# Five transposes of an attention layer moved from TensorE to DVE squares and device memory, in a pipeline four rows deep

**Trace summary.** The page is one execution under the profiler, slowest core; times in us unless marked ns, Lnnn a source line. Parts: engine busy times, 40 slices in busy tenths (PEclk is TensorE's granted clock), DMA queues, the critical chain, the costliest instruction groups (busy, mean ns, idle before and its releaser), DMA issues.

```text
span 2299.3 us, 37133 instructions
## 1 busy us (share of the span) xinstructions
PE 2256.2 (98%) x12104; PEld 1822.1 (79%) x12104; DVE 1139.6 (50%) x2452; ACT 859.0 (37%) x3092; POOL 834.3 (36%) x652
## 2 busy tenths in 40 slices
PE   4899999999999999999999999999999999999999
PEld 1688888888888888888888888888888888878887
DVE  4744545445445445445445445445454454454453
ACT  2433333334334334334334333333334343343343
POOL 2543333433432433433433423433334334324331
PEclk9999999999999999999999999999999999999999
DMA  7311111121121121121121121111111211211211
GB/s 276 132 65 64 54 65 55 54 73 52 58 73 50 60 73 50 60 73 50 60 73 46 64 72 47 64 61 55 67 55 55 73 50 60 73 50 60 73 41 42
DMA packets 60636, 154.11 MB, mean 67 GB/s; under 512 B 14800, under 2 KB 14928, under 8 KB 60624
## 3 DMA queue, kind: packets, MB, share of 16 engines
q1 hardware_dynamic: 60624, 153.96, 19.1%
HBM read 119.86 MB, written 34.08 MB: 67 GB/s over the span
## 4 chain that ended last, share of the span: by engine, by line
PE 96%; DVE 2%; DMA 1%; ACT 1%; issue 0%; POOL 0%; SPq 0%; ACTq 0%; DVEq 0%
PE bank_g L352 16%; PE bank_b L352 15%; PE bank_a L352 15%; PE bank_h L352 15%; PE bank_c L352 12%; PE bank_e L412 4%; PE bank_f L412 4%; PE bank_g L437 3%; PE bank_h L437 3%; PE bank_e L424 2%; PE bank_f L424 2%; PE bank_b L397 1%; PE bank_a L397 1%; DMA ring<-in_w_ada 1%; PE bank_d L379 1%; PE bank_d L390 1%
## 5 line engine op out<-in xcount | busy, mean ns | idle before, releaser
L352 PE MATMUL bank_g<-wo,yt 128*128 128x512 f32 x1536 | 397.3, 401 | 0.1
L352 PE MATMUL bank_a<-wq,ht 128*128 128x512 f32 x1536 | 386.1, 401 | 0.0
L352 PEld LDWEIGHTS bank_b<-wq,ht 128*128 128x128 f32 x1536 | 283.4, 188 | 108.0 <-issue 51.1
L352 PE MATMUL bank_b<-wq,ht 128*128 128x512 f32 x1536 | 368.5, 395 | 0.0
L352 PE MATMUL bank_h<-wo,yt 128*128 128x512 f32 x1512 | 356.7, 392 | 0.0
L352 PEld LDWEIGHTS bank_g<-wo,yt 128*128 128x128 f32 x1536 | 274.4, 188 | 102.2 <-issue 51.1
L919 POOL TENSOR_TENSOR rstd<-var_eps,minus_half 128x1 f32<-128x1 f32 x64 | 37.0, 578 | 840.0 <-DVE var_eps L680 840.0
L352 PEld LDWEIGHTS bank_h<-wo,yt 128*128 128x128 f32 x1512 | 283.9, 188 | 62.0
L352 PEld LDWEIGHTS bank_a<-wq,ht 128*128 128x128 f32 x1536 | 279.8, 189 | 55.2
L547 ACT ACTIVATE probs<-bank_e,neg_max 128x128 f32<-128x128 f32 x508 | 179.9, 366 | 344.2 <-DVE neg_max L786 344.2
L935 POOL TENSOR_TENSOR probs<-probs,inv_sums 128x512 f32<-128x512 f32 x254 | 259.2, 1042 | 92.7 <-DVE inv_sums L795 92.7
(11 more groups left out here) (113 smaller groups left out, 3036.5 us busy)
## 6 DMA issues: line engine op xcount, KB each, us to landing
q_nat<-in_x SPq DMA_DIRECT2D x64, 512.0 KB, 3.3
xt<-in_x_t SPq DMA_DIRECT2D x64, 512.0 KB, 3.4
res<-in_x SPq DMA_DIRECT2D x64, 512.0 KB, 4.2
out_y<-res SPq DMA_DIRECT2D x128, 256.0 KB, 2.0
ring<-in_w_ada SPq DMA_DIRECT2D x16, 512.0 KB, 5.1
ring<-in_w_q SPq DMA_DIRECT2D x8, 512.0 KB, 6.5
ring<-in_w_o SPq DMA_DIRECT2D x8, 512.0 KB, 3.7
ring<-in_w_kd SPq DMA_DIRECT2D x2, 512.0 KB, 5.3
```

Source lines behind the costliest of these rows:

```text
L352: mm = pe.matmul(bank_ap, stationary(s, k), moving(m, k), start=(k == 0 and (s, m) == PASSES[0]), stop=(k == n_k - 1 and (s, m) == PASSES[ ...
```

**Timings so far.**

| | before |
|---|---|
| median of 3 runs | 2299.47 us (2298.49 to 2300.07) |
| span of the profiled execution | 2299.3 us |
| mean granted clock of TensorE | 0.996 |
| TensorE busy | 2256.2 us, 98% |
| DVE busy | 1139.6 us, 50% |
| ACT busy | 859.0 us, 37% |
| POOL busy | 834.3 us, 36% |
| DMA | 154.11 MB, 19.1% of 16 engines' span |
| chain that ended last | PE 96%, DVE 2%, DMA 1%, ACT 1% |

**Task.**

```python
# x (64, 128, 1024), cond (64, 1024), all float32; 16 heads of 64, 4 key/value heads, latent 256
scale, shift = split(cond @ W_ada.T + b_ada)
h = layernorm(x) * (1 + scale[:, None]) + shift[:, None]
q = rope(heads(h @ Wq.T))
ckv = h @ Wkd.T
k, v = rope(heads(ckv @ Wku.T)), heads(ckv @ Wvu.T)
attn = softmax(q @ k.T / 8)          # 128 tokens are one block: nothing is masked
out = x + merge(attn @ v) @ Wo.T
```

**Change tried.** Each transpose becomes three steps: DVE turns every 32x32 square in place (`square_*`), a DMA writes the result to device memory, and a second DMA reads it back with the squares in their places (`across`). The operands are then split from SBUF, and the low parts of h, ckv and q move from DVE to POOL. x is normalised on DVE ahead of its transpose; the second input `x_turned` goes. Weights and tables are permuted on the host to fit. The engines now work on four rows at once, and TensorE's slot has a new order. The core of it:

```diff
+    def across(dram):
+        return dram.rearrange("(i a) r x -> (a r) i x", a=SQ)
...
+            def write_p(b, p):
+                    sp.wait_ge(p_squared[p], b + 1)
...
+                    sp.dma_start(along(p_dram[p]), psq[:, :, :, :].rearrange("p r c b -> p (r c b)")
+                                 ).then_inc(p_written[p], 16)
+            def read_p(b, p):
+                    sp.wait_ge(p_written[p], 16 * (b + 1))
+                    sp.dma_start(probs[p][:, :, :, :].rearrange("p h j s -> p (h j s)")
+                                 .rearrange("p (i x) -> p i x", i=NSQ), across(p_dram[p])).then_inc(pt_loaded[p], 16)
...
+            def out_product(b, n, half):
+                    if half == 0:
+                        pe.wait_ge(y_ready[0], b + 1)
+                    if half == 1 or n == 1:
+                        pe.wait_ge(y_ready[1], b + 1)
...
+            def slot(i, parity):                      # TensorE
+                pv_product(i - 3, 1, 1 - parity)
+                out_product(i - 3, 0, 0)
+                if past(i, 1):
+                    q_product(i - 1, 0)
+                ckv_product(i)
+                out_product(i - 3, 1, 0)
+                out_product(i - 3, 0, 1)
+                out_product(i - 3, 1, 1)
+                q_product(i, 1)
+                pv_product(i - 2, 0, parity)
+                scores(i - 1, 0)
+                kv_product(i)
+                scores(i - 1, 1)
...
+            def slot(i, parity):                      # ACT
+                exps(i + 1, 0)
+                exps(i + 1, 2)
+                exps(i + 1, 1)
+                copy_v(i + 2, parity)
+                exps(i + 1, 3)
+                split_y_hi(i, 1)
+                modulate_lower(i + 4)
...
+            def split_h_hi(b):                        # DVE
+                    dve.wait_ge(h_lower, b + 1)
+                    dve.wait_ge(h_upper, b + 1)
+                    if again(b):
+                        dve.wait_ge(ckv_done, b)
+                        dve.wait_ge(q_done[0], b)
+                        dve.wait_ge(q_done[1], b)
+                    dve.tensor_copy(ht[:, 0, :, :].rearrange("p c (i b) -> p i c b", b=SQ), xt[:, :, :, :]
+                                    ).then_inc(h_hi, 1)
...
+            def square_p(b, p):
+                    dve.wait_ge(probs_ready[2 * p], b + 1)
+                    dve.wait_ge(probs_ready[2 * p + 1], b + 1)
...
+                    dve.transpose(squares(psq), probs[p][:, :, :, :].rearrange("p h j s -> p (h j s)")
+                                  .rearrange("p (c r b) -> p c r b", r=NSQ, b=SQ)).then_inc(p_squared[p], 1)
...
+            def slot(i):                              # DVE
+                if past(i, 1):
+                    split_h_hi(i - 1)
+                square_k(i - 2)
+                maxima(i - 3, 1)
+                invert(i - 3, 0)
+                maxima(i - 3, 3)
+                square_p(i - 3, 0)
+                turn_q(i - 2, 0)
+                split_y_lo(i - 4, 1)
+                invert(i - 3, 1)
+                square_ckv(i - 1)
+                square_q(i - 2, 0)
+                turn_q(i - 2, 1)
+                row_stats(i + 1)
+                square_q(i - 2, 1)
+                aggregate(i + 1)
+                square_p(i - 3, 1)
+                split_kt_lo(i - 2)
+                normalise(i + 1)
+                add_residual(i - 4, 0)
+                add_residual(i - 4, 1)
+                square_x(i + 1)
+                modulate_upper(i)
+                maxima(i - 2, 0)
+                split_y_lo(i - 3, 0)
+                turn_k(i - 1)
+                maxima(i - 2, 2)
...
+            def split_h_lo(b):                        # POOL
+                    pool.wait_ge(h_hi, b + 1)
+                    part = [ht[:, s, :, :].rearrange("p c (i b) -> p i c b", b=SQ) for s in range(2)]
+                    pool.tensor_tensor(part[1], xt[:, :, :, :], part[0].bitcast(F32), ALU.subtract
+                                       ).then_inc(ht_ready, 1)
```

More of the change, by code:

```diff
@@ L19, with adaln_gqa_attention @@
 RING = 4
+SQ = 32
+NSQ = P // SQ
 PASSES = ((0, 0), (0, 1), (1, 0))
 PARTS = 2
[L27 removed]
+def adaln_gqa_attention(nc: bass.Bass, x, cond_t, w_ada, b_ada, w_q, w_kd, w_kv, w_o, rope, out):
     B, T, C = x.shape
@@ L45, in sem, with sems @@
             return ctx.enter_context(nc.semaphore(name))
+        def sems(name, n):
+            return [sem(f"{name}{k}") for k in range(n)]
         wq = sb("wq", [P, PARTS, KC, C], F32R)
+        with ExitStack() as early:
+            ada_w = early.enter_context(nc.sbuf_tensor("ada_w", [P, ADA, C], F32))
         wo = sb("wo", [P, PARTS, KC, C], F32R)
@@ L90, in adaln_gqa_attention @@
+        neg_max = sb("neg_max", [P, KV * PER_KV])
+        sums = sb("sums", [P, KV * PER_KV])
+        inv_sums = sb("inv_sums", [P, KV * PER_KV])
+        pa = sb("pa", [P, 2, PER_KV, P])
+        with ExitStack() as early:
+            ring = early.enter_context(nc.sbuf_tensor("ring", [P, RING, C], F32))
+        pb = sb("pb", [P, 2, PER_KV, P])
+        yt = sb("yt", [P, PARTS, 2, PER_KV, P], F32R)
+        res = sb("res", [P, C])
+        probs = (pa, pb)
         with ExitStack() as early:
@@ L101, in adaln_gqa_attention, with squares @@
         Q_BANK = (A, Bk)
-        S_BANK = (E, F)
-        STATS = D[:, LATENT:LATENT + 2 * P]
+        S_BANK = (E, F, A, D)
         Y_BANK = (G, H)
[L106 to L119, removed]
+        def squares(ap):
+            return ap.rearrange("p r c b -> p c r b")
@@ L124, in adaln_gqa_attention @@
         mod_loaded = sem("mod_loaded")
[L125 to L128, removed]
+        ada_loaded = sems("ada_loaded", KC)
+        chunk_loaded = sems("chunk_loaded", RING)
         ident_zero = sem("ident_zero")
         ident_ready = sem("ident_ready")
+        half_set = sem("half_set")
+        kt_zeroed = sem("kt_zeroed")
         ada_done = sem("ada_done")
@@ L173, in adaln_gqa_attention @@
-        kt_ready = sem("kt_ready")
[L174 to L183, removed]
+        v_ready = sem("v_ready")
+        k_added = sem("k_added")
+        k_squared = sem("k_squared")
@@ new lines, in adaln_gqa_attention @@
+        max_ready = sems("max_ready", 4)
+        exp_done = sems("exp_done", 4)
+        inv_ready = sems("inv_ready", 2)
+        probs_ready = sems("probs_ready", 4)
+        p_squared = sems("p_squared", 2)
+        p_written = sems("p_written", 2)
+        pt_loaded = sems("pt_loaded", 2)
+        pv_done = sems("pv_done", 2)
+        y_hi = sems("y_hi", 2)
+        y_ready = sems("y_ready", 2)
+        res_loaded = sem("res_loaded")
+        out_done = sems("out_done", 2)
+        out_added = sems("out_added", 2)
@@ L194, in adaln_gqa_attention @@
-        POOLS = [("q", 2), ("q", 3), ("o", 1), ("o", 3)]
-        LOWS = [c for c in SPLIT if c not in POOLS]
+        POOLS = [c for c in CHUNKS if c[0] == "o" and c[1] % 2]
+        LOWS = [c for c in CHUNKS if c not in POOLS]
         def split_done(chunk):
@@ L222, in split_of, with live, past @@
             return lambda part: weight[:, part, k, :]
+        def live(b):
+            return not isinstance(b, int) or 0 <= b < B
         def again(b):
-            return not (isinstance(b, int) and b == 0)
+            return not isinstance(b, int) or b > 0
+        def past(b, row):
+            return not isinstance(b, int) or b > row
         block = ctx.enter_context(nc.Block())
@@ L273, in _ @@
             sp.dma_start(tables[:, :, :], rope).then_inc(const_loaded, 16)
-            late_q = CHUNKS.index(("q", EARLY_Q))
-            load_chunks(CHUNKS[RING:late_q])
-            load_x(1)
-            load_chunks(CHUNKS[late_q:late_q + RING])
-            load_xt(1)
+            for k in range(4):
+                load_ada(k)
+            write_x(0)
+            for k in range(4, 7):
+                load_ada(k)
+            load_x(1)
+            read_x(0)
+            load_ada(7)
+            for n in range(RING):
+                load_chunk(n)
@@ L279, in _ @@
+            write_x(1)
+            for n in range(RING, 8):
+                load_chunk(n)
             load_x(2)
-            load_chunks(CHUNKS[late_q + RING:late_q + 2 * RING])
             sp.wait_ge(mod_ready, 2)
             sp.dma_start(mod_dram, mod_all[:, :, :]).then_inc(mod_stored, 16)
-            load_chunks(CHUNKS[late_q + 2 * RING:])
+            read_x(1)
+            load_chunk(8)
+            load_chunk(9)
             sp.wait_ge(mod_stored, 16)
[L286 to L290, removed]
@@ L311, in _ @@
-            slot(0, True, True)
-            with sp.Fori(1, B - 3) as i:
-                slot(i, True, True)
-            slot(B - 3, True, True, third=False)
-            slot(B - 2, True, False)
-            slot(B - 1, False, False)
+            load_mod(1)
+            write_ckv(0)
+            load_chunk(10)
+            read_ckv(0)
+            load_chunk(11)
+            load_chunk(12)
+            def slot(i):
```

(350 more changed lines are left out.)

899 lines of the change are left out of this document (303 added, 596 removed).

**After the run.** Run time went up by 18.0%.

| | before | after |
|---|---|---|
| median | 2299.77 us (2298.49 to 2302.49) | 2714.11 us (2712.96 to 2714.69) |
| ratio, 95% interval | | 1.180 (1.178 to 1.182): slower |
| one row in the loop | 34.80 us | 40.96 us |
| mean granted clock of TensorE | 0.996 | 0.914 |

What follows compares the result with a forecast made beforehand. TensorE alone was taken to bound the kernel before; a row becomes 31.8 + 3.6 + 3.2 = 38.6 us, and 64 rows with 72 us of ends and some 25 us of draining make about 2570 us, range 2380 to 2740.

Steps and rivals of the forecast that it cites:

- The transposes out of TensorE: TensorE's row: 30 transposes at 0.10 us each go, 3.0 us less of 34.80 us.
- The wait for ht: TensorE between q_product(i-1, 0) and ckv_product(i): waits some 3.6 us for DVE's cast (0.75 us) and POOL's subtraction (about 2.4 us).
- The wait for y: TensorE at out_product(i-3, 1, 0): y_ready comes about 10 us after the q product, 3 us after ckv; 3.2 us a row.
- the clock: TensorE after the waits: a lower clock would add to the time; no size given.
- what is left is 31.8 us a row: TensorE's row once the transposes' 3.0 us are taken from 34.80 us.
- the ends: Outside the 64 rows: 72 us of start and tail and some 25 us for draining a deeper pipeline.
- the round trips through memory: Transfers to device memory and back: they have most of a row to land; no time added.

**Why the prediction was right.**

The forecast was 2570 us, slower, with a range of 2380 to 2740; 2714 us lies near its upper end. It gave a reason: ht has one buffer, and the new order puts its last reader for one row straight ahead of its first reader for the next. That is the main cause. With a second buffer for ht alone (the low part of w_kd left out to make room) the kernel took 2293 us against the 2714 us of the change and the 2300 us of the kernel before: the one buffer costs 421 us, somewhat more than the whole loss.

In a row of the loop, 34.80 us before and 40.96 us after, the terms were:

- **The transposes out of TensorE: forecast -3.0 us, measured -3.4.** With two buffers for ht and the score weights read from neighbouring columns a row took 31.42 us, and the kernel 2124 us. The gain was there, and the change spent nearly three times as much (6.8 + 2.7 us, below). By the starts of TensorE's groups the 30 transposes themselves took 2.9 us of the row before; the other 0.5 us came off the products, mostly those of q and the output (22.6 us a row before, 22.1 us in that run).
- **The wait for ht: forecast 3.6 us, measured 3.67.** DVE's cast (0.69 us) and POOL's subtraction (2.34 us) lie between the two products with nothing to cover them. The copy of v, which empties the PSUM bank that ckv writes and runs behind ACT's exponentials, came 0.3 us later still and ended the wait; it too hangs on DVE's order behind the cast.
- **The wait for y: forecast 3.2 us; in its place a lower clock, over nearly the same time.** y is the output of attention, split by DVE late in the order behind the cast, and the output product after ckv needs it. It was ready 9.0 us after the q product, 10 were forecast. But no such wait stands in a usual row, since the ckv product ran at a granted clock of 0.50 and took 5.46 us in place of 3.02. The forecast named the clock only as something that might add. It added 0.3 us a row at most: with the wait for ht filled by matmuls that nobody reads, ckv took 3.1 us, TensorE then waited 2.33 us for y, and a usual row took 40.64 us; in 15 of 63 rows the clock fell behind that second halt, and the kernel took 2719 us. Only with y also split earlier did it come to 2570 us. The lower clock filled a wait, and the two must not be summed. All told the one buffer costs 40.96 - 34.15 = 6.81 us a row, by the run with two; the forecast had 6.8. That it met so closely is partly chance: the two halts are 3.67 + 2.33 = 6.0 us, and the 0.8 us more, of which the lower clock is 0.3, made up for a y that came 1 us sooner than forecast.
- **The score weights: not forecast, 2.7 us a row.** The step that failed is "what is left is 31.8 us a row": it took every remaining matmul at its old price. The change reads q back with four heads side by side, so a head's weights are every fourth column of qt, 16 bytes apart, and a load takes 329 ns, 188 before. Taken from neighbouring columns in the otherwise unchanged kernel (with the heads mixed) they took 190 ns, and the kernel 2540 us. The Trainium skill ("SBUF — State Buffer", section "Door 1: The DMA port swizzle") gives SBUF lines of 16 bytes and a penalty for each access that goes to a new one; the trace agrees with it, and ckvt, whose columns are 8 bytes apart, loads in 198 ns; other distances were not run.

Of the 144 us between forecast and time, 40.96 - 38.6 = 2.36 us a row are 151 us (2.7 for the score weights, less 0.4 that the transposes gave beyond their forecast); the ends came out 7 us shorter than the forecast's 97.

That the round trips through memory are hidden was right: DMA's share rose from 19% to 48% of the span, and with both costs mended TensorE had no gap in 1200 us at 62%.

**What to carry to other kernels.**

Before a reordering is timed, go through every buffer with one copy and ask what TensorE does between its last reader and its next first reader; if nothing does, the whole refill is on the path, and every engine whose order starts with that refill starts late with it. Taking work off the bounding engine gives its full worth only if the operands of what stays keep their layout: a transpose that leaves the weights strided sends part of the bill back. And a slow stretch that lies over a wait is hardly a second cost, 0.3 us a row here: fill or shorten one alone, and see if the other comes out.

**What the hardware showed.**

- In the change a halt of TensorE of 3.67 us was followed by 5.4 us at a granted clock of 0.50, the lower of its two levels (1.2 and 2.4 GHz). With that halt filled, a halt of 2.33 us left the clock at 1.00 in the product behind it in most rows, and in 15 of 63 that product took 4.4 us and more in place of 3.0. With the score weights from neighbouring columns one row even ran ckv at 1.00 behind the halt of 3.67 us, and the clock was 0.64 over the product after the next halt, of 2.33 us: a single halt's length did not settle it here. The Trainium skill ("TensorE: Matmul & The Clock Gate", section "Part 1: The HAM clock gate") lists two states of the gate by activity, 1.2 GHz idle and 2.4 GHz busy; 0.50 and 1.00 agree. The stretch that reads 0.88 in the change holds both, 0.50 to 1312.20 us and 1.00 from 1312.70 us on.
- DVE's square transpose of 1024 float32 columns took 1.25 us where it wrote runs of 32 neighbouring elements (P, x), and that of 512 columns 1.10 us where it wrote every fourth element (q): 1.2 and 2.1 ns a column. No run changed the write alone, so that the stride is the reason is not shown.
